# The last three sublayers of a hybrid transformer run as one stream of 24 items

**Profile.** The page is one execution under the profiler, slowest core; times in us unless marked ns, Lnnn a source line. Parts: engine busy times, 40 slices in busy tenths (PEclk is TensorE's granted clock), DMA queues, the critical chain, the costliest instruction groups (busy, mean ns, idle before and its releaser), DMA issues. The chain is left out here.

```text
span 3744.3 us, 88994 instructions
## 1 busy us (share of the span) xinstructions
PE 3417.2 (91%) x35122; PEld 2784.6 (74%) x35122; DVE 2364.8 (63%) x6005; ACT 1895.3 (51%) x4671; POOL 800.3 (21%) x814
## 2 busy tenths in 40 slices
PE   6989888999999999999997898997999877769998
PEld 5777766888888888888886677775788755547887
DVE  4666646787877787777774566665555455645554
ACT  3555435666666666666663454554444233434442
POOL 2332312222222232222232232321000010100000
PEclk9999989999999999999998899998999988979999
DMA  5000000000000000000001200000000000000000
GB/s 214 1 1 1 1 9 19 20 22 19 19 19 19 19 19 19 19 19 19 19 19 58 106 1 1 1 1 1 1 1 1 1 1 1 1 1 1 1 1 23
DMA packets 51616, 67.75 MB, mean 18 GB/s; under 512 B 4994, under 2 KB 40322, under 8 KB 49666
## 3 DMA queue, kind: packets, MB, share of 16 engines
q1 hardware_dynamic: 51202, 62.05, 5.2%
HBM read 59.48 MB, written 2.56 MB: 17 GB/s over the span
## 5 line engine op out<-in xcount | busy, mean ns | idle before, releaser
L1285 DVE SCALAR_TENSOR_TENSOR d_acc<-d_raw,d_taps,d_acc 128x255 f32<-128x255 f32 (+2 forms) x1152 | 642.8, 599 | 146.7 <-ACT d_raw L1275 133.1
L1510 ACT COPY d_power<-bank 128x768 f32<-128x768 f32 x320 | 259.0, 810 | 217.2 <-PE bank L1503 217.2
L2291 ACT ACTIVATE m_probs<-bank,m_nmax 128x128 f32<-128x128 f32 (+1 forms) x512 | 166.2, 436 | 266.0 <-DVE m_nmax L2283 266.0
L1273 ACT ACTIVATE d_acc<-bank,d_tap_bias,d_taps 128x256 f32<-128x256 f32 x384 | 196.0, 561 | 167.1 <-PE bank L1254 160.6
L698 POOL TENSOR_TENSOR a_q<-a_rope 64x512 f32<-64x512 f32 x128 | 163.3, 1276 | 277.0 <-DVE a_rope L688 236.6
L738 ACT ACTIVATE a_area<-bank,a_nmax 128x128 f32<-128x128 f32 x256 | 93.6, 366 | 174.6 <-DVE a_nmax L729 174.4
L688 DVE TENSOR_TENSOR a_rope<-bank,a_sinT 32x512 f32<-32x512 f32 x256 | 177.4, 693 | 5.7
L765 ACT COPY a_area<-bank 128x512 f32<-128x512 f32 (+1 forms) x260 | 138.3, 580 | 73.6 <-PE bank L756 72.5
L675 PE MATMUL bank<-a_latT,a_wq 128*128 128x256 f32 x512 | 166.9, 408 | 6.7 <-DVE a_rope L688 4.5
L183 POOL TENSOR_TENSOR rstd<-var_eps,minus_half 128x2 f32<-128x2 f32 x64 | 45.9, 717 | 554.9 <-DVE var_eps L165 418.6
L1313 POOL TENSOR_TENSOR d_qT<-d_acc,d_sigm 128x512 f32<-128x512 f32 x64 | 84.4, 1319 | 368.0 <-ACT d_sigm L1295 368.0
(11 more groups left out here) (294 smaller groups left out, 9370.7 us busy)
## 6 DMA issues: line engine op xcount, KB each, us to landing
d_alpha<-d_alpha_rows SPq DMA_DIRECT2D x64, 256.0 KB, 3.5
d_g_decay<-d_running_rows SPq DMA_DIRECT2D x32, 258.0 KB, 3.4
a_w_o<-in_a_w_o SPq DMA_DIRECT2D x2, 2048.0 KB, 16.6
a_area<-in_a_q_nope SPq DMA_DIRECT2D x2, 1536.0 KB, 8.1
x<-in_x SPq DMA_DIRECT2D x8, 256.0 KB, 16.6
d_wk<-in_d_wk SPq DMA_DIRECT2D x1, 2048.0 KB
d_wq<-in_d_wq SPq DMA_DIRECT2D x1, 2048.0 KB
d_wv<-in_d_wv SPq DMA_DIRECT2D x1, 2048.0 KB
```

Of the source, the lines that this page charges most:

```text
L1273: nc.scalar.activation(acc[:, r % 3, j], b_proj[:, j * T:(j + 1) * T], ACT.Identity, scale=taps[:, r // 2, h, 3:4], bias=tap_bias[:, r // ...
L1285: last = nc.vector.scalar_tensor_tensor(out=acc[:, r % 3, j, d:T], in0=raw[:, r % 2, j, 0:T - d], scalar=taps[:, r // 2, h, 3 - d:4 - d], ...
L1510: nc.scalar.copy(power[:], b_step[:, :, 0:3 * P]).then_inc(g.step_out, 1)
L2291: last = nc.scalar.activation(probs[:, s % 2, i, cols], heads[:, i, cols], ACT.Exp, bias=nmax[:, s % 2, t, i:i + 1])
```

**Timings so far.**

- time, median of 3 (lowest, highest): 3744.82 us (3743.2, 3748.74)
- span of the profiled execution: 3744.3 us
- TensorE matmul busy: 3417.2 us, 91%, 35122 instructions
- VectorE busy: 2364.8 us, 63%
- ScalarE busy: 1895.3 us, 51%
- GpSimd busy: 800.3 us, 21%

**Task.**

```python
def _L1_attn_b_ref(x, Wq, bq, Wk, bk, Wv, bv, Wo, bo):      # 16 heads of 16
    def _rope(x):
        ...
        x_rot = jnp.concatenate([-x[..., d // 2:], x[..., :d // 2]], axis=-1)
        return x * jnp.cos(C) + x_rot * jnp.sin(C)
    q = _rope(proj(Wq, bq)); k = _rope(proj(Wk, bk)); v = proj(Wv, bv)
    ...                                                      # causal softmax attention
    return jnp.einsum('bte,fe->btf', y, Wo) + bo

def _L1_ffn_ref(hidden_states, ln1_w, ln2_w, Wq, Wk, Wv, Wo, A, B, W_in_base, W_up_base, W_down):
    residual = hidden_states
    attn = _attention(_rmsnorm(hidden_states, ln1_w), Wq, Wk, Wv, Wo)   # 16 heads of 16, causal
    mod = MOD_SCALE * jnp.tanh(attn @ A)
    h = _rmsnorm(residual, ln2_w)
    gate = jax.nn.silu(h @ W_in_base.T + mod * (h @ A) @ B)
    return residual + gate * (h @ W_up_base.T) @ W_down.T               # hidden width 1024

...
x = x + _L1_ffn_ref(_layernorm(x), ...)
x = x + _L1_attn_b_ref(_layernorm(x), ...)
x = x + _L1_ffn_ref(_layernorm(x), ...)
```

**Change tried.** The three calls become one function, `small_stream`, over 24 items (a sequence in a sublayer) in the order `ORDER`, four slots each, so 96 slots. What closes an item (the four hidden steps of a feed-forward item, the output product of a rotary item) goes into a queue, and `closing_jobs` gives it out to later slots at 0.72 a slot, and at one a slot over the last twelve. The tokens of eight items, the modulation of four and the attention outputs of three are kept for it. The rotated copies of the projections (weights with swapped halves) are gone: ScalarE adds the bias and takes the projection out of PSUM, VectorE exchanges partitions with a shuffle and multiplies by the sines, GpSimd multiplies by the cosines and adds. The heads of two slots are put into the 16-row halves of each 32-row group before they are turned, so `wo` has 256 rows instead of 512 padded ones, and the output product and the modulation product take two chunks instead of four. Each sequence is stored when its last item is closed, instead of all at the end. `need(eng, sem, count)` waits for a count above zero, as `after` did.

```diff
--- before.py
+++ after.py
...
+FFN, ROTARY = "F", "R"
+ORDER = ([(FFN, b) for b in range(5)] +
+         [(ROTARY, 0), (FFN, 5), (ROTARY, 1), (FFN, 6), (ROTARY, 2), (FFN, 0), (ROTARY, 3), (FFN, 7),
+          (FFN, 1), (ROTARY, 4), (FFN, 2), (ROTARY, 5), (FFN, 3), (ROTARY, 6), (ROTARY, 7)] +
+         [(FFN, b) for b in range(4, NB)])
+ITEMS = len(ORDER)
+SLOTS = ITEMS * SETS
+
+RANK = [sum(kind == ORDER[j][0] for kind, _ in ORDER[:j]) for j in range(ITEMS)]
+F_ITEMS = [j for j in range(ITEMS) if ORDER[j][0] == FFN]
+LATE = SLOTS - 12
+TOKENS_DEEP = 8
+MOD_DEEP = 4
+OT_DEEP = 3
+
+
+def closing_jobs():
+
+
+
+    jobs, waiting, credit, s = {}, [], 0.0, 0
+    while s <= SLOTS or waiting:
+        if s % SETS == 0 and 0 < s <= SLOTS:
+            j = s // SETS - 1
+            kind = ORDER[j][0]
+            waiting += [(kind, j, n) for n in range(HIDDEN_STEPS if kind == FFN else 1)]
+        credit = min(credit + (0.72 if s < LATE else 1.0), 1.99) if waiting else 1.0
+        if waiting and credit >= 1.0:
+            jobs[s] = waiting.pop(0)
+            credit -= 1.0
+        s += 1
+    return jobs
+
+
...
+        def stats_dve(dve, j):
+            kind, b = ORDER[j]
+            producers = [i for i in range(j) if ORDER[i][1] == b]
+            if producers:
+                need(dve, g.residual_done, producers[-1] + 1)
+            ln_stats_dve(core, dve, j - 1, b)
...
+        def bias_act(act, j, r_):
+
+            m = ROUNDS * RANK[j] + r_
+            need(act, g.qk_in_psum, ROUNDS * j + r_ + 1)
+            need(act, g.shuffled, m)
+            need(act, g.cos_ready, m)
             for n in range(2):
-                nc.vector.scalar_tensor_tensor(
-                    out=rope1[:, n], in0=b_gate[:, n * T:(n + 1) * T], scalar=bias_qk[:, n, r_:r_ + 1],
-                    in1=cos[:, n], op0=ALU.add, op1=ALU.mult)
-                last = nc.vector.scalar_tensor_tensor(
-                    out=rope2[:, n], in0=b_up[:, n * T:(n + 1) * T],
-                    scalar=bias_qk[:, 2 + n, r_:r_ + 1], in1=sin[:, n], op0=ALU.add, op1=ALU.mult)
-            last.then_inc(g.qk_products.sem, 1)
-
-        def rope_pool(pool, b, r_):
-            after(pool, g.qk_products, ROUNDS * b + r_ + 1)
-            after(pool, g.scores_in_psum, SETS * (b - 1))
-            after(pool, g.qk_ready, ROUNDS * (b - 1))
-            nc.gpsimd.tensor_tensor(qk[:, b % 2, r_], rope1[:], rope2[:], ALU.add)\
-                .then_inc(g.qk_sum.sem, 1)
+                last = nc.scalar.activation(biased[:, n], b_side[:, n * T:(n + 1) * T], ACT.Identity,
+                                            bias=wr.bias_qk[:, n, r_:r_ + 1])
+            last.then_inc(g.biased, 1)
+
+        def rotate_dve(dve, j, r_):
+
+            m = ROUNDS * RANK[j] + r_
+            need(dve, g.biased, m + 1)
+            need(dve, g.qk_sum, m)
+            nc.vector.stream_shuffle(flat(sines[:]), flat(biased[:]), [i ^ (HD // 2) for i in range(32)])\
+                .then_inc(g.shuffled, 1)
+            need(dve, g.shuffled, m + 1)
+            nc.vector.tensor_tensor(sines[:], sines[:], wr.sin[:], ALU.mult).then_inc(g.sin_ready, 1)
+
+        def rotate_pool(pool, j, r_):
+            m = ROUNDS * RANK[j] + r_
+            need(pool, g.biased, m + 1)
+            need(pool, g.qk_sum, m)
+            nc.gpsimd.tensor_tensor(cosines[:], biased[:], wr.cos[:], ALU.mult)\
+                .then_inc(g.cos_ready, 1)
+            need(pool, g.cos_ready, m + 1)
+            need(pool, g.sin_ready, m + 1)
+            need(pool, g.scores_in_psum, SETS * (j - 1))
+            need(pool, g.qk_ready, ROUNDS * (j - 1))
+            nc.gpsimd.tensor_tensor(qk[:, j % 2, r_], cosines[:], sines[:], ALU.add)\
+                .then_inc(g.qk_sum, 1)
+
+        def rotary_query_act(act, j, r_):
+            need(act, g.qk_sum, ROUNDS * RANK[j] + r_ + 1)
+            own_rows_act(act, j, r_, qk[:, j % 2, r_, 0]).then_inc(g.qk_ready, 1)
+
...
         def oT_dve(dve, s):
 
-            b, k = s // SETS, s % SETS
-            blocks = lambda ap: ap.rearrange("p (a c) -> p a c", c=VW)
-            after(dve, g.pv_in_psum, s + 1)
-            after(dve, g.scaled, s)
-            nc.vector.transpose(turned[:], b_side[:, 0:T]).then_inc(g.turned.sem, 1)
-            after(dve, g.turned, s + 1)
+            j, k = s // SETS, s % SETS
+            cols = slice(HD * (k % 2), HD * (k % 2 + 1))
+            need(dve, g.pv_in_psum, s + 1)
+            need(dve, g.scaled, s)
+            nc.vector.transpose(turned[:], b_side[:, 0:T]).then_inc(g.turned, 1)
+            need(dve, g.turned, s + 1)
             nc.vector.reciprocal(recip[:], blocks(turned[:])[:, :, HD:HD + 1])\
-                .then_inc(g.recip_ready.sem, 1)
-            after(dve, g.recip_ready, s + 1)
-            after(dve, g.oT_ready, s)
-            nc.vector.tensor_tensor(blocks(scaled[:]), blocks(turned[:]),
-                                    recip[:].broadcast_to([P, T // VW, VW]), ALU.mult)\
-                .then_inc(g.scaled.sem, 1)
-            after(dve, g.scaled, s + 1)
-            if ffn:
-                after(dve, g.mod_in_psum, b)
-            else:
-                after(dve, g.y_steps, s - SETS + 1)
-            nc.vector.transpose(oT[:, k], scaled[:]).then_inc(g.oT_ready.sem, 1)
-
-
-        def out_pe(pe, s):
-            b, k = s // SETS, s % SETS
-            after(pe, g.oT_ready, s + 1)
-            if k == 0:
-                pe.wait_ge(*core.x_updated(b, 0))
-            for t in range(NT):
-                last = nc.tensor.matmul(b_y[:, t * D:(t + 1) * D], oT[:, k, t * P:(t + 1) * P],
-                                        wo[:, k], start=(k == 0 and t == 0), stop=(k == SETS - 1),
+                .then_inc(g.recip_ready, 1)
+            need(dve, g.recip_ready, s + 1)
+            need(dve, g.oT_ready, s // 2)
+            nc.vector.tensor_tensor(blocks(scaled[:])[:, :, cols], blocks(turned[:])[:, :, 0:HD],
+                                    recip[:].broadcast_to([P, T // VW, HD]), ALU.mult)\
+                .then_inc(g.scaled, 1)
+            if k % 2 == 1:
+                need(dve, g.scaled, s + 1)
+                if is_ffn(j - OT_DEEP):
+                    need(dve, g.mod_in_psum, RANK[j - OT_DEEP] + 1)
+                elif is_rotary(j - OT_DEEP):
+                    need(dve, g.y_steps, last_y(j - OT_DEEP))
+                nc.vector.transpose(oT[:, j % OT_DEEP, k // 2], scaled[:]).then_inc(g.oT_ready, 1)
+
+
+        def out_pe(pe, j):
+            need(pe, g.oT_ready, 2 * (j + 1))
+            need(pe, g.residual_done, j)
+            for c in range(KC):
+                for t in range(NT):
+                    last = nc.tensor.matmul(b_y[:, t * D:(t + 1) * D],
+                                            oT[:, j % OT_DEEP, c, t * P:(t + 1) * P], wr.o[:, c],
+                                            start=(c == 0 and t == 0), stop=(c == KC - 1),
+                                            skip_group_check=True)
+            last.then_inc(g.y_steps, 1)
+
+        def mod_pe(pe, j):
+
+            need(pe, g.oT_ready, 2 * (j + 1))
+            for n, (w, act) in enumerate(((wf.oa, oT[:, j % OT_DEEP]), (wf.a2, xT[:, j % TOKENS_DEEP]))):
+                for c in range(KC):
+                    last = nc.tensor.matmul(b_side[:, n * T:(n + 1) * T], w[:, c], act[:, c],
+                                            start=(c == 0), stop=(c == KC - 1))
+            last.then_inc(g.mod_in_psum, 1)
...
+        def hidden_at(s):
+            kind, j, step = JOBS.get(s, (None, 0, 0))
+            return (j, step) if kind == FFN else None
+
+        def out_at(s):
+            kind, j, _ = JOBS.get(s, (None, 0, 0))
+            return j if kind == ROTARY else None
+
+        def closed_at(s):
+
+            h = hidden_at(s - 2)
+            return h[0] if h and h[1] == HIDDEN_STEPS - 1 else out_at(s - 2)
+
...
             def _(pe):
-                for k in range(SETS):
-                    side_pe(pe, 0, k)
-                for s in range(ALL):
-                    b, k, f = s // SETS, s % SETS, s - SETS
-                    if s < SLOTS:
+                for s in range(FIRST, ALL_SLOTS):
+                    j, k = s // SETS, s % SETS
+                    mod = k == 0 and s <= SLOTS and is_ffn(j - 1)
+                    if 0 <= s < SLOTS:
                         scores_pe(pe, s)
                     if 0 < s <= SLOTS:
                         pv_pe(pe, s - 1)
-                    if ffn and 0 <= f < SLOTS:
-                        gate_up_pe(pe, f)
-                    mod = ffn and k == 0 and 0 <= f < SLOTS
+                    if hidden_at(s):
+                        gate_up_pe(pe, *hidden_at(s))
                     if mod:
-                        mod_pe(pe, b - 1)
-                    else:
-                        side_pe(pe, b + 1, k)
-                    if s < SLOTS:
+                        need(pe, g.turned, s)
+                        mod_pe(pe, j - 1)
```

(164 more changed lines are left out.)

636 lines of the change are left out of this document (278 added, 358 removed).

**Outcome.** Faster: a run takes 3.3% less time than it did.

The changed kernel takes 3620.65 us (median of four runs, 3615.3 to 3623.8) against 3744.01 us for the kernel before in the same comparison, a ratio of 0.9668 with a 95% interval of 0.9655 to 0.9682. The forecast was 3627 us. The profiled execution spans 3618.2 us.

A forecast was written before the change was run, and what follows sets the result against it. TensorE was taken to bound feed-forward slots, and the chain from scores to copies the rotary slots. Slots with steps 684, without 306, start 45 and tail 25 gave 1060 against 1180 us, so 3627 us, range 3575 to 3690.

The forecast's parts named there:

- More comes from the order than from the removed work: Whole changed stage: bare slots taking hidden steps, plus two sublayer starts and one feed-forward tail gone, outweigh the removed TensorE work.
- The removed work: TensorE matmul records dropped: 15 us in 16 feed-forward items, 52 us in 8 rotary items, partly hidden.
- The wait of ScalarE for GpSimd: In a bare slot ScalarE no longer stands 1.7 us for GpSimd's sum ahead of its copies, 37.5 us in 22 slots.
- The sum: Changed stage, from 2565 us to the end: slot, start and tail terms give 1060 us against 1180, stated as 118 less.
- start to the first slot: Start of the changed stage with weight preparation, forecast at 45 us.
- slots with a step: Some 60 slots with a hidden step beside attention at 11.4 us, 684 us.
- slots without: 36 slots without a hidden step at 8.5 us: 10.0 less the removed matmuls and ScalarE's wait, 306 us.
- last steps: Tail of four steps at the end of the changed stage, 25 us.
- Seams: Between sublayers: two starts and one feed-forward tail, near 20 and 25 us each, go.
- The feared loss by the clock: An uneven clock after the idle stretches of bare slots may take 20 to 30 us back.

**Why the prediction was right on the time, and where its steps missed.**

The forecast was 3627 us, 118 us less than before, and the kernel took 3620.65 us, 123 us less. The gain has three main causes: TensorE work removed, 56 to 58 us; the other new instructions, 27 to 29 us, of which 17 in the rotary slots, where a wait chain was cut; two seams between sublayers gone, 50 us. The mixed order of the items takes 12 us back. Each figure is the difference of two kernels that follow each other on a way from the kernel before to the changed one: three streams with the removed work repeated (3716 us), three streams (3659 us), one stream in the order of the sublayers (3609 us), the mixed order (3621 us). So they add up by construction: by the ratios 29 + 58 + 51 - 13, 124 us before rounding. Taken in another order, the steps could be priced differently.

- **"More comes from the order than from the removed work" was wrong.** This is the step that failed. With the new instructions but three separate streams, one for each sublayer, the kernel took 3659 us, 87 us less than before. Joining the three into one stream in the same order gave another 50 us, 3609 us. Mixing the items, the part that was to let bare slots take hidden steps, made it 3621 us. So the order as a whole gave 38 us, and the removed work 56. Joining changes the number of slots with a step beside attention only from 56 to 60, and mixing leaves it at 60.

- **The removed work was called partly hidden; put into the new code, none of it is.** The prediction priced it at 67 us by the busy time of a record (0.24 to 0.30 us). Repeating as many matmul records, 256, cost 56 us with three streams (3716 against 3659 us), 0.22 us each, and 50 to 55 us in the changed kernel. The price per record was too high: a group's busy time also counts the tails of its records (four take 1.03 us, but the next four start 0.86 us after them), and in the rotary stretch a granted clock of 0.89. And the claim that bare slots hide a part of it doesn't hold there. A 79% busy TensorE was read as slack for any work, but in the new code the slack lies at two fixed places, behind the value product and ahead of the next masks. The projections stand between the wait for `turned` (1.51 us of idle time before them) and transposes that start as soon as they end. In the kernel before there was no wait for `turned`; whether its slots would have hidden a part of this work stays open.

- **The wait of ScalarE for GpSimd was read rightly, but its worth wasn't.** The prediction took 1.7 us off every bare slot, as ScalarE's copies stood that long behind the sum. The 37.5 us are those of 11 slots in 22, 3.4 us each. They are gone. In the traces TensorE's stand before the masks fell from 2.60 to 0.74 us in such a slot. But a new wait came behind the value product, 1.51 us, as the rotary projections moved into the bank of the outputs: in 31 rotary slots TensorE's idle time was 69 us before and 72 us with three streams. The slots gained from all that isn't removed work 0.55 us each (9.87 us before, 9.32 us with three streams and the removed work repeated, 17 us in 31 slots), and this shows as matmuls at a higher granted clock (0.89 before, 0.98 after) and not as less idle time. It pays to keep the wait out even so: a longer wait of the same kind, put back together with an earlier place for VectorE's rotation, cost 75 us (3735 against 3659 us), with the clock in these slots at 0.87 again.

- **The sum held in part by luck: its errors cancelled.** Its own terms give 1060 against 1180 us, 120 us and not 118, which is rounding. From 2565 us to the end, the terms were forecast and measured as follows.

| us | forecast | measured |
|---|---|---|
| start to the first slot | 45 | 22 |
| slots with a step | 60 at 11.4, 684 | 59 at 10.9, 643 |
| slots without | 36 at 8.5, 306 | 28 at 9.3 and 8 with an output product at 10.2, 342 |
| last steps | 25 | 45, with the last slot |
| sum | 1060 | 1053 |

In one slot after another, work moves over the border: a step's down product stands in the next slot, and so a bare slot behind a step is longer (9.8 us) and a step behind a bare slot shorter (9.9 us). Bare slots behind bare slots take 8.3 us, near the 8.5 forecast. The additive count of slots is near for the sum of both kinds (990 against 985 us, one slot fewer, as the last one stands with the last steps) and off for each.

- **Seams were sized fairly.** Two starts at 20 us and a tail at 25 make 65 us; measured are 50 us. The new instructions had made the seams themselves shorter, by 14 us together (67.0 to 56.5 and 35.5 to 31.9 us from a last slot to the next first one), which is about the difference.

- **The feared loss by the clock, 20 to 30 us, didn't show against the kernel before, but a part of it is there against the sublayer order.** The granted clock over the whole stage rose from 0.94 to 0.96. Over the 95 slots the changed kernel's matmul records were busy 901.5 us, and as many in the sublayer order 886.7 us, at a higher clock; that is 15 us. The two views (start:end, length, busy and instructions of TensorE, its weight loads, VectorE, ScalarE, GpSimd; then granted clock, DMA share, GB/s), the changed kernel first:

```profile
2586.90:3572.80 985.90, 901.54 (x7026) 721.01 (x7025) 558.39 (x1141) 457.38 (x1280) 94.73 (x91) 0.97 0.01 3
2592.50:3560.60 968.10, 886.69 (x7026) 711.92 (x7025) 552.55 (x1141) 457.24 (x1280) 94.71 (x91) 0.99 0.01 3
```

The clock falls in single slots. Where a rotary item follows a feed-forward item and its first slot has no hidden step, the modulation product waits for the outputs just finished, with nothing else for TensorE. The changed kernel's timeline and granted clock in such a slot, which took 14.6 us:

```profile
2959.76 2.05 PE L2436 MATMUL bank<-s_oT,m_woa 128*128 128x256 f32 x4 [2.72 <-DVE s_oT L2417]
2961.59 1.91 PE L2436 MATMUL bank<-s_xT,m_wa 128*128 128x256 f32 x4
2963.30 2.74 PE L2361 MATMUL bank<-ident,s_probs 128*128 128x128 f32 x12
```

```profile
2940.00:2955.00 15.00, 15.00 (x107) 1.00 0.01 2
2955.00:2960.00 5.00, 2.28 (x37) 0.91 0.00 0
2960.00:2965.00 5.00, 5.00 (x16) 0.50 0.00 0
```

TensorE stood 2.72 us, the granted clock was 0.50 (1.2 GHz) in the 5 us that follow, and twelve transposes took 2.74 us instead of 1.47. The Trainium skill, in "TensorE: Matmul & The Clock Gate", section "Part 1: The HAM clock gate", gives half rate, 1.2 GHz, as the state of an idle array; the trace agrees with its 0.50. Three bare slots of this kind took 13.0, 14.6 and 14.5 us, as long as a modulation slot with a step (13.1 us), where 12 of the other 14 bare slots behind a step take 8.2 to 8.6 us. In the sublayer order every modulation slot carries a step, and no bare slot is spent on one.

This is how the changed kernel loses, but not why a mixed order loses. With the same mixed order and closing steps given out at one a slot, all 15 modulation slots carry a step, and the kernel still took 3617 us, 8 us more than the sublayer order at that rate (3609 us). The 95 slots took 982 us, against 986 in the changed kernel and 968 in the sublayer order. There the loss stands in the slots behind a modulation slot, where VectorE's rotation comes ahead of the step's gate: TensorE waits up to 2.74 us for the gate's output, and four such slots take 12.9 to 14.6 us instead of 10.1 to 10.3. What both have in common, and whether an order exists that avoids both, stays open.

**What to carry to other kernels.**

Before work is called hidden in an engine's idle time, look at what it stands between in program order: the 1.73 us of repeated projections came through whole in slots in which TensorE was idle for 2.2 us (1.51 and 0.74). A producer that waits for another engine ahead of a copy that frees a bank is best moved one slot later, but count what replaces its wait: here a stand of 2.60 us fell to 0.74, a new one of 1.51 us came from a shared bank, and the gain was 0.55 us a slot. Joining stages pays by the drained tail and the start (25 us a seam here) without any mixing of items. And before stages are mixed, look at every engine's program order in the slots that result: filling the slots in which TensorE waited for a result just made only moved the loss to VectorE's queue (3617 against 3621 us, with overlapping intervals).

**What the runs showed of the hardware.**

- The exchange of partitions within groups of 32 on a 128x512 float32 tile took VectorE 727 ns (median of 16, 720 to 743), little more than a product of the same size (693 ns).
- VectorE's product with the sines (two float32 inputs, 128x512) took 0.69 us in 9 of the 16 cases of the changed kernel, and 1.08 to 1.10 us in the other 7. In those 7, and in none of the 9, GpSimd's product with the cosines was still running as it began. One of the 7: GpSimd from 2968.72 to 2969.99 us, VectorE from 2969.46 us. With the wait put back it took 1.10 us beside GpSimd in the same way. The overlap was 0.53 us in the case shown and the loss 0.39 us. The Trainium skill, in "SBUF — State Buffer", section "SBUF: two separate sides", says that GpSimd and a VectorE operation with two SBUF inputs lock a shared pair of ports for a whole instruction, the other waiting, when the GpSimd operation reads SBUF too. The trace agrees as far as it goes: the loss is near the overlap, somewhat under it. No run here isolates it.

```profile
2968.72 1.27 POOL L2240 TENSOR_TENSOR s_cosines<-s_biased,b_cos 128x512 f32<-128x512 f32 x1 [9.72 <-ACT s_biased L2222]
2969.46 1.08 DVE L2234 TENSOR_TENSOR s_sines<-s_sines,b_sin 128x512 f32<-128x512 f32 x1
```

- A matmul record of 256 columns in float32 costs 0.22 us where TensorE's work bounds the slot (56 us for 256 of them), while the profile's mean duration of one is 380 to 390 ns, since they overlap.
